# Products with low parts moved to the end of each projection unit, and x transposed split into high and low by contraction block

### Which function is being tuned?

```python
xn = _layernorm(x, ln_gamma, ln_beta)
q = (xn @ w_q).reshape(B, SQ, NUM_HEADS, DIM_HEAD)
kv = context @ w_kv
k, v = jnp.split(kv, 2, axis=-1)
scores = jnp.einsum('bqhd,bkhd->bhqk', q * SCALE, k)
attn = jax.nn.softmax(scores, axis=-1)
out = jnp.einsum('bhqk,bkhd->bqhd', attn, v).reshape(B, SQ, INNER)
out = out @ w_out + b_out
return out * jnp.tanh(gate[0])
...
x = x + jnp.tanh(g_xattn[0]) * _L0_xattn_ref(_layernorm(x), ctx_1024, ctx_1024)
x = x + jnp.tanh(g_ffn[0]) * _L0_ffn_ref(_layernorm(x), ...)
x = x + jnp.tanh(g_xattn[1]) * _L1_xattn_ref(_layernorm(x), ctx_1024, ...)
x = x + jnp.tanh(g_ffn[1]) * _L1_ffn_ref(_layernorm(x), ...)
```

### What does the change do?

The K, V and Q units get functions of their own. K and V run all products of two high parts first, then those with the low part of the context, and then those with the low part of the weights, and wait for each part just ahead of it. Q runs the products of the high part of x, with both parts of the weights, block by block, and then those of the low part. The output projection does the same within an octet. The high part and the low part of the transposed x are each made in two instructions, with a step of the semaphore for each block.

```diff
-        w.await_split(pe, {"K": w.KEY, "V": w.VALUE, "Q": w.QUERY}[kind])
...
+    def halves(self, pe, bank, weights, moving, first, last):
+        for j in range(2):
+            for kk in range(weights.shape[1]):
+                ins = pe.matmul(bank[:, j * 2 * P:(j + 1) * 2 * P], weights[:, kk, j * P:j * P + P], moving[:, kk, :],
+                                start=first and j == 0 and kk == 0,
+                                stop=last and j == 1 and kk == weights.shape[1] - 1)
+        return ins
+
+    def fill_keys(self, pe, bank, p, n):
+        w = self.w
+        wh, wl = (t[:, n] for t in w.part(w.KEY))
+        ch, cl = (t[:, p].rearrange("p k b t -> p k (b t)") for t in (w.ch, w.cl))
+        pe.wait_ge(w.high_done[w.KEY], n + 1)
+        pe.wait_ge(w.ctx_high_done, p + 1)
+        self.halves(pe, bank, wh, ch, True, False)
+        pe.wait_ge(w.ctx_low_done, p + 1)
+        self.halves(pe, bank, wh, cl, False, False)
+        pe.wait_ge(w.low_done[w.KEY], n + 1)
+        return self.halves(pe, bank, wl, ch, False, True)
+
+    def fill_queries(self, pe, bank, p, n):
+        w = self.w
+        wh, wl = (t[:, n] for t in w.part(w.QUERY))
+        first, second = (slice(kk, kk + 1) for kk in range(K2))
+        pe.wait_ge(w.high_done[w.QUERY], n + 1)
+        pe.wait_ge(self.x_high, K2 * p + 1)
+        self.halves(pe, bank, wh[:, first], self.xh[:, first], True, False)
+        pe.wait_ge(w.low_done[w.QUERY], n + 1)
+        self.halves(pe, bank, wl[:, first], self.xh[:, first], False, False)
+        pe.wait_ge(self.x_high, K2 * p + 2)
+        self.halves(pe, bank, wh[:, second], self.xh[:, second], False, False)
+        self.halves(pe, bank, wl[:, second], self.xh[:, second], False, False)
+        pe.wait_ge(self.x_low, K2 * p + 1)
+        self.halves(pe, bank, wh[:, first], self.xl[:, first], False, False)
+        pe.wait_ge(self.x_low, K2 * p + 2)
+        return self.halves(pe, bank, wh[:, second], self.xl[:, second], False, True)
+
+    def fill_values(self, pe, bank, p, n):
...
+        for kk in range(K2):
+            pe.matmul(out, ch[:, kk], wh[:, :, kk], start=kk == 0, stop=False)
+        pe.wait_ge(w.ctx_low_done, p + 1)
+        for kk in range(K2):
+            pe.matmul(out, cl[:, kk], wh[:, :, kk], start=False, stop=False)
+        pe.wait_ge(w.low_done[w.VALUE], n % 2 * 2 + 2)
+        for kk in range(K2):
+            ins = pe.matmul(out, ch[:, kk], wl[:, :, kk], start=False, stop=kk == K2 - 1)
...
-            act.wait_ge(self.x_low, p)
+            act.wait_ge(self.x_low, K2 * p)
         for kk in range(K2):
-            ins = act.activation(self.xTf[:, kk, :], bank[:, kk * 2 * P:(kk + 1) * 2 * P], ACT.Identity,
-                                 bias=bet[:, kk:kk + 1], scale=gam[:, kk:kk + 1])
-        ins.then_inc(self.copied[i % 2], 1)
+            act.activation(self.xTf[:, kk, :], bank[:, kk * 2 * P:(kk + 1) * 2 * P], ACT.Identity,
+                           bias=bet[:, kk:kk + 1], scale=gam[:, kk:kk + 1])\
+               .then_inc(self.x_affine if kk == 0 else self.copied[i % 2], 1)
+        act.wait_ge(self.x_affine, p + 1)
+        act.activation(self.xh[:, 0], self.xTf[:, 0], ACT.Copy).then_inc(self.x_high, 1)
         act.wait_ge(self.copied[i % 2], i // 2 + 1)
-        act.activation(self.xh[:], self.xTf[:], ACT.Copy).then_inc(self.x_high, 1)
+        act.activation(self.xh[:, 1], self.xTf[:, 1], ACT.Copy).then_inc(self.x_high, 1)
 
     def low_input(self, dve, p):
-        dve.wait_ge(self.x_high, p + 1)
-        dve.tensor_tensor(self.xl[:], self.xTf[:], self.xh[:].bitcast(F32), ALU.subtract).then_inc(self.x_low, 1)
+        for kk in range(K2):
+            dve.wait_ge(self.x_high, K2 * p + kk + 1)
+            dve.tensor_tensor(self.xl[:, kk], self.xTf[:, kk], self.xh[:, kk].bitcast(F32), ALU.subtract)\
+               .then_inc(self.x_low, 1)
...
-        pe.wait_ge(s["ot_low"], u + 1)
+        pe.wait_ge(s["ot_high"], u + 1)
...
-        for cc in range(u % 2 * KC // 2, (u % 2 + 1) * KC // 2):
-            ins = three_passes(pe, self.W[b], self.oh[:, cc, :], self.ol[:, cc, :],
-                               wh[:, cc, :], wl[:, cc, :], cc == 0, cc == KC - 1)
+        octet = range(u % 2 * KC // 2, (u % 2 + 1) * KC // 2)
+        for cc in octet:
+            pe.matmul(self.W[b], self.oh[:, cc, :], wh[:, cc, :], start=cc == 0, stop=False)
+            pe.matmul(self.W[b], self.oh[:, cc, :], wl[:, cc, :], start=False, stop=False)
+        pe.wait_ge(s["ot_low"], u + 1)
+        for cc in octet:
+            ins = pe.matmul(self.W[b], self.ol[:, cc, :], wh[:, cc, :], start=False, stop=cc == KC - 1)
```

### Where does the old version spend its time?

One profiled execution on the slowest core, in us unless ns is written; L12 is line 12 of the kernel. 1 busy time (PEld: TensorE's weight loads), 2 busy tenths in 40 slices (PEclk: granted clock), 3 DMA queues, 4 the chain that ended last, 5 costly groups with the idle time before them and its releaser, 6 DMA issues.

```text
span 254.8 us, 4845 instructions; the slowest of 8 cores (253.2 to 254.8 us)
## 1 busy us (share of the span) xinstructions
PE 246.5 (97%) x1700; PEld 212.8 (84%) x1700; DVE 180.7 (71%) x385; ACT 147.8 (58%) x391; POOL 120.3 (47%) x114
## 2 busy tenths in 40 slices
PE   8999999898999999999999999999999999999994
PEld 6677678688898888998988888888888888888893
DVE  2756868875698997659676576868686767676676
ACT  2799896655999995454463544444453535363422
POOL 2579892744000162493797635353525353534202
PEclk9999999999999999999999999999999999999999
DMA  6962710000700010224134323233342424240002
GB/s 177 298 209 58 228 50 3 0 3 1 188 0 3 0 64 3 64 68 120 29 97 123 123 68 119 74 113 93 94 121 67 122 66 125 62 126 0 0 3 82
DMA packets 7799, 20.66 MB, mean 81 GB/s; under 512 B 864, under 2 KB 1632, under 8 KB 7520
## 3 DMA queue, kind: packets, MB, share of 16 engines
q1 hardware_dynamic: 7488, 20.09, 27.0%
q10 hardware_dynamic: 288, 0.26, 0.3%
HBM read 19.83 MB, written 0.52 MB: 80 GB/s over the span
## 4 chain that ended last, share of the span: by engine, by line
PE 88%; DVE 6%; issue 2%; ACT 1%; DVEq 1%; POOL 0%; ACTq 0%
PE banks L67 23%; PE banks L68 22%; PE banks L69 22%; PE banks L736 3%; PE banks L131 3%; PE banks L751 3%; PE banks L333 3%; PE banks L770 3%; PE banks L460 2%; DVE x_normed L200 1%; DVE block L1185 1%; PE banks L476 1%; PE banks L639 1%; PE banks L486 1%; PE banks L893 1%
## 5 line engine op out<-in xcount | busy, mean ns | idle before, releaser
L1144 POOL TENSOR_TENSOR w_low<-w_raw,w_high 128x768 fp32r<-128x768 f32 x34 | 62.7, 1848 | 53.1 <-ACT w_high L1118 53.1
L1133 ACT ACTIVATE gu_high<-gu 128x512 fp32r<-128x512 f32 (+1 forms) x35 | 21.6, 620 | 72.9 <-PE banks L69 67.4
L1185 DVE SCALAR_TENSOR_TENSOR block<-banks,combine,block 128x256 f32<-128x256 f32 x130 | 54.0, 477 | 1.8 <-PE banks L69 1.8
L67 PE MATMUL banks<-hT_high,w_high 128*128 128x512 f32 (+1 forms) x144 | 55.2, 383 | 0.0
L68 PE MATMUL banks<-hT_high,w_low 128*128 128x512 f32 (+1 forms) x144 | 54.9, 381 | 0.0
L69 PE MATMUL banks<-hT_low,w_high 128*128 128x512 f32 (+1 forms) x144 | 54.5, 378 | 0.0
L1154 DVE TENSOR_TENSOR gu<-silu,banks 128x512 f32<-128x512 f32 x34 | 23.4, 688 | 38.5 <-ACT silu L1125 38.4
L67 PE MATMUL banks<-w_high,gu_high 128*128 128x256 f32 x136 | 38.3, 281 | 0.4 <-DVE block L1185 0.4
L69 PE MATMUL banks<-w_low,gu_high 128*128 128x256 f32 x136 | 38.2, 281 | 0.0
L68 PE MATMUL banks<-w_high,gu_low 128*128 128x256 f32 x136 | 38.2, 281 | 0.0
L69 PEld LDWEIGHTS banks<-hT_low,w_high 128*128 128x128 f32 x144 | 27.0, 188 | 5.6
(11 more groups left out here) (153 smaller groups left out, 480.2 us busy)
## 6 DMA issues: line engine op xcount, KB each, us to landing
w_raw<-in_experts SPq DMA_DIRECT2D x34, 384.0 KB, 3.3
attn_w_raw<-in_attn_w SPq DMA_DIRECT2D x2, 1024.0 KB, 6.0
attn_w_raw<-in_attn_keys SPq DMA_DIRECT2D x4, 256.0 KB, 5.9
attn_w_raw<-in_attn_values SPq DMA_DIRECT2D x2, 512.0 KB, 8.7
constants_b<-in_pack_b SPq DMA_DIRECT2D x1, 607.0 KB, 10.9
ctx<-in_ctx SPq DMA_DIRECT2D x2, 256.0 KB, 9.3
block<-in_piece_b SPq DMA_DIRECT2D x1, 256.0 KB, 2.8
block<-in_piece_x SPq DMA_DIRECT2D x1, 256.0 KB, 4.5
```

Source lines behind the costliest of these rows:

```text
L67: pe.matmul(out, ah, bh, start=first, stop=False)
L1133: act.activation(self.gh[:, e % 2, t], self.gu[:, e % 2, t], ACT.Copy).then_inc(s["hi_done"], 1)
L1144: pool.tensor_tensor(self.wl[:, r, :], self.raw[:, e % RAW, :], self.wh[:, r, :].bitcast(F32), ALU.subtract)\
L1185: dve.scalar_tensor_tensor(xb, self.outputs(e, b), self.router.comb[:, b, e:e + 1], xb, ALU.mult, ALU.add)\
```

### What were the times without the change?

| | |
|---|---|
| time, median of 3 runs | 256.92 us (256.7 to 257.37) |
| profiled execution, its own time | 256.7 us |
| span of its slowest core | 254.8 us |
| TensorE products (PE) | busy 246.5 us, 97% |
| VectorE (DVE) | busy 180.7 us, 71% |
| ScalarE (ACT) | busy 147.8 us, 58% |
| GpSimd (POOL) | busy 120.3 us, 47% |
| chain that ended last | PE 88%, DVE 6%, issue 2% |
| VectorE, 128x256 (block, x130) | 477 ns mean |

### Faster or slower?

The changed kernel took 255.41 us in the median of 6 runs, beside 257.14 us for the kernel before, both timed in the same session. The medians hold every run and the ratios leave out those in which some cores were granted a lower clock: here one of the six, at 286.88 us with four cores at a clock of 0.82 to 0.85, without which the median is 255.25 us (256.63 and 255.83 us in the two later sessions). Two later sessions with the same changed kernel gave 256.69 us beside 256.78 (0.9987, interval 0.9970 to 1.0004) and 256.15 us beside 257.16 (0.9954, interval 0.9931 to 0.9976). The mean of the three ratios is 0.9960, which is 1.0 us.

What follows compares the result with a forecast made beforehand. TensorE, busy 97% of the span, was taken to bound the kernel. A gain of 0.9 us less a loss of 0.15, some 0.75 us, gave 256.2 us, range 255.6 to 256.9.

Steps and rivals of the forecast that it cites:

- The wait ahead of the query unit: First query unit of the second pair: starting with high-part products removes nearly all of 1.11 us of TensorE idle time.
- the cap: Scores at 67.28 need the first unit's exponentials, running until 66.36, so TensorE comes only about 0.8 to 0.9 us earlier.
- The price in the first pair: VectorE's low part in two instructions adds some 0.2 us before the gate sums; about 0.15 us lost at the first feed-forward.
- Keys, values and the output projection: These units showed no waits for low parts, so reordering them brings nothing.
- 0.9 less 0.15: Whole kernel: gain at the second pair's query unit less the loss in the first pair, some 0.75 us.

### Why the forecast had the direction right and the size wrong

The forecast was 256.2 us, in a range from 255.6 to 256.9; the measured time was 255.41 us.

**The main cause.** Ahead of the experts the change takes out 0.98 us, the same on all cores and in all three sessions. The unit of queries that waited for the low part of x starts with products of the high part: from the first scores of the second attention to the last it takes 27.38 us instead of 28.17, which is 0.79. A gap in VectorE's instruction stream is gone: from there to the first expert product 16.59 us instead of 16.85, which is 0.26. And 0.07 us is lost between the transposition of the first pair and those first scores, 11.42 against 11.35. Some 0.05 us is lost again behind it (from the first expert product to the first down product, 10.71 against 10.65 us). Three sessions of the changed kernel average to a ratio of 0.9960, 1.0 us, near this sum; but they lie at 1.73, 0.09 and 1.01 us by their medians, so it is the stages that carry the sum. The slowest core hides part of the gain: in the second session the mean of all eight cores' spans, over the executions that the ratio counts, was 253.62 us beside 254.22, and in the third 253.28 beside 254.37.

The 1.73 us of the first session (257.14 to 255.41) is some 0.75 us more than that. The traces point to a rhythm of the expert stage that falls differently in each execution, though only one execution per session is traced: a core in the slower one takes 1.4 us longer there, and the slowest core sets the time. In the first session's traces no core of eight was in it after the change, and three before. In the second session five cores were, with the same program, and the median was 256.69 us. That the first session came out below the forecast's range was therefore mostly luck; the medians of the other two lie inside it. Like with like, the traced executions without any such core took 256.41 us before and 255.57 and 255.55 us after, a difference of 0.85 us.

**The wait ahead of the query unit** was forecast to bring 0.8 to 0.9 us, of 1.1 us of idle time, capped by the exponentials that the next scores need. It brought 0.79: the unit starts 1.18 us earlier after the scores, and 0.40 of that is gone again by the next scores, 0.31 of it as a wait for the last exponential. The mechanism and the cap were right; the sum took the upper end, 0.9. What is shown beside it: the new order does this by itself. With the high and the low part of x undivided, the scores took 27.39 us.

**The price in the first pair** was put at 0.15 us, because two VectorE instructions of some 0.45 us would replace one of 0.68. Two take 0.75, and 0.07 us was lost. The new order without the split loses nothing there (11.35 us). This error and the 0.11 us too much for the wait nearly cancel: together the two terms were put at 0.75 and came to 0.72.

**Keys, values and the output projection** were said to bring nothing. Reordered alone they gave 257.29 us beside 257.21, a ratio of 1.0017 (0.9999 to 1.0036), with the 1.1 us wait still there. A small loss is not ruled out: the transposition of the first pair starts at 49.5 to 49.8 us, in the mean of eight cores, in the four traces with this reordering, and at 49.4 us in the four traces that have neither it nor the added memsets.

**The step that failed was the sum, "0.9 less 0.15": a term of 0.26 us was missing.** It added up only what happens beside the edited instructions, and took the rest of the program as unmoved. Two instructions more on VectorE move every later instruction in its stream. Before, VectorE stood still for 0.43 us ahead of one variance aggregate, on all cores, with its operand there; the normalised x was late, and with it the router's transposition on TensorE. With x split, or with nothing but two small memsets added, the gap is not there, and the stretch is 16.6 us. The Trainium skill, in "Runtime: NRT & Kernel Launch", section "Instruction fetch mechanics", says that an engine's instructions are refilled in blocks of 256 and that the cost of crossing a block is "mostly hidden". The trace agrees that a fetch goes with the stop, which at 0.43 us was not hidden. Among the DMA packets are some of kind "instruction". On all 32 cores with the gap (four traces) one starts 0.65 to 0.98 us behind the start of the late aggregate, and on all 40 cores without it one starts 0.77 to 1.12 us ahead of the aggregate. The two memsets, which took this gap away, opened another of 0.41 us near 34 us, ahead of an instruction on VectorE that a packet then follows by 0.66 to 0.97 us, as at the first gap; that is one reason why the whole time of that kernel, 256.81 us beside 256.78 for the kernel before, did not fall. The packets that keep step with VectorE move 8 KB each and lie some 128 of its instructions apart in the trace, where that section of the Trainium skill has 256. That the fetch is what VectorE waits for fits all of this, but no run changed the fetch alone. The 8 KB packets in the kernel before on core 6, from 100 to 101 us, and after the change on core 4, from 98 to 99 us (number, MB, share of 16 engines):

```profile
q14 instruction: 1, 0.01, 3.5%
```

```profile
q14 instruction: 1, 0.01, 2.0%
```

The first starts at 100.53, behind the aggregate at 99.86; the second at 98.46, ahead of the aggregate at 99.27.

A second thing came with it, and is not in the 0.98 us. On 9 of the 32 cores traced with the gap (four traces of eight cores), one further instruction on VectorE took 0.94 to 0.98 us instead of 0.42, and the experts' first stretch 0.5 us more. In the kernel before, the rows of core 5, and then of core 0, VectorE and GpSimd in each:

```profile
108.38 0.98 DVE L200 TENSOR_SCALAR x_normed<-block,n_mv,n_rstd 128x256 f32<-128x256 f32 x1 [0.93 <-POOL n_rstd L194]
108.48 0.73 POOL L935 TENSOR_TENSOR hT_low<-hT,hT_high 128x256 fp32r<-128x256 f32 x1
```

```profile
108.02 0.42 DVE L200 TENSOR_SCALAR x_normed<-block,n_mv,n_rstd 128x256 f32<-128x256 f32 x1 [0.93 <-POOL n_rstd L194]
...
108.12 0.91 POOL L935 TENSOR_TENSOR hT_low<-hT,hT_high 128x256 fp32r<-128x256 f32 x1
```

The two start 0.10 us apart, and either VectorE or GpSimd is held up. After the change core 0 shows them 0.18 us apart, and VectorE is never the one that waits, on any of 24 cores in three traces:

```profile
107.73 0.41 DVE L200 TENSOR_SCALAR x_normed<-block,n_mv,n_rstd 128x256 f32<-128x256 f32 x1 [0.93 <-POOL n_rstd L194]
```

```profile
107.91 0.82 POOL L982 TENSOR_TENSOR hT_low<-hT,hT_high 128x256 fp32r<-128x256 f32 x1 [0.22 <-ACT hT L950]
```

The Trainium skill, "SBUF — State Buffer", section "SBUF: two separate sides", has VectorE, in some of its instructions, and GpSimd share a pair of ports as a lock held for a whole instruction. The trace agrees: VectorE's instruction ends at 109.36, 0.15 us behind the end of GpSimd's at 109.21. The Trainium skill gives the pair there to whichever starts first; by the recorded starts VectorE is 0.10 us ahead on both cores and loses on one of them, so starts this close do not tell who holds it.

**The range failed for another reason.** It was set from the kernel's few times before, as if the expert stage took the same time in each session. With 1.4 us that come and go on single cores, and a time set by the slowest of eight, medians of the same changed kernel ran from 255.41 to 256.69 us. What puts a core into one rhythm or the other stays open. Three traces of either kind hold 5 slow cores of 24, with the change (0, 5 and 0) and without the new query order (3, 0 and 2); that is too few to say that the odds are the same.

### What carries over to other kernels?

Where a product is made of parts that arrive one after another, start with those that are there; look at what the engine then meets, because here 0.40 of 1.18 us was gone again by the next scores, most of it in a wait for the exponentials. An added instruction also shifts everything behind it on its engine: look for gaps put down to "issue" in the profile, and try two idle instructions ahead of them before crediting the edit; they can also open a stop of the same size elsewhere, as the two memsets did here. A gain of half a per cent on eight cores is not settled by one session: compare stage by stage, core by core, and repeat the kernel before itself.

### What did the runs show of the hardware that was not expected?

The products of the experts run in one of two rhythms that last to the end of the stage. The granted clock is 1.00 in both (117 to 250 us), the products and their order are the same, and the profile shows no more idle time on TensorE in the slower one. The starts of the first gate products of two experts that follow each other, in the kernel before, on core 0 and then on core 4:

```profile
183.98 0.39 PE L67 MATMUL banks<-hT_high,w_high 128*128 128x512 f32 x1
...
188.11 0.39 PE L67 MATMUL banks<-hT_high,w_high 128*128 128x512 f32 x1
```

```profile
184.53 0.40 PE L67 MATMUL banks<-hT_high,w_high 128*128 128x512 f32 x1
...
188.71 0.40 PE L67 MATMUL banks<-hT_high,w_high 128*128 128x512 f32 x1
```

An expert takes 4.13 us in one and 4.18 us in the other. In the quicker one about half of the down products start 113 or 114 ns apart and the mean is 116 ns; in the slower one nearly all start 117 to 119 ns apart, mean 118, and one of their weight loads in three takes 192 ns instead of 188. The gate products start 229 ns apart in the mean in the quicker one and 231 in the slower. Over some 30 experts this is the 1.4 us.
